# The product of attention weights and values of eight tiles: one run of matmuls in place of two halves

### What does this kernel compute?

```python
x = _layernorm(x + gcn(x, adj, ...))                    # layer 0
x = _layernorm(x + attention1(x, ..., adj))             # layer 1
x = _layernorm(x + gru(x, adj, adj, ...))               # layer 2, three steps
x = _layernorm(x + attention3(x, adj, ...))             # layer 3

# attention, for each of 16 batches
attn = jnp.einsum('bhnd,bhmd->bhnm', q, k) * scale      # 512 x 512 for each head
attn = softmax(masked attn)
o = jnp.einsum('bhnm,bhmd->bhnd', attn, v)              # "values" in the kernel
```

### What was edited?

`PARTS` is 1 in place of 2. The loop over the parts adds one piece of an estimated 1.9 us in place of two of 1.05 us each; that piece waits, in the scheduler, for the eight copies and for `rsum`. In the program, the wait for `rsum` stays where it was, between the last matmul and the transposes of the factors. The matmuls are the same ones in the same order. Since the scheduler reads the pieces, the order of the rest of the program is laid out anew.

```diff
 SPARE = 8
 HI, LO = 0, 1
-PARTS = 2
+PARTS = 1
```

### What did one profiled run look like?

How to read it: one execution, slowest core, us unless ns; L and a number is a source line. 1 busy time by engine, 2 the same in 40 slices (tenths; PEclk the granted TensorE clock), 3 DMA queues, 4 the chain that set the end, 5 groups by cost and what they waited for, 6 DMA issues and landing times.

```text
span 2740.2 us, 52235 instructions
## 1 busy us (share of the span) xinstructions
PE 2617.4 (96%) x17448; PEld 2060.4 (75%) x17448; DVE 1990.4 (73%) x6107; ACT 1923.1 (70%) x4278; POOL 722.0 (26%) x1065
## 2 busy tenths in 40 slices
PE   4999999999999999999999999999999999999997
PEld 3777777787777878777777777878777787777775
DVE  5767858767687785867778687685867868665776
ACT  3757857768586685868758587685957758674776
POOL 1222331321413222132231413223132321323211
PEclk8999999999999999999999999999999999999999
DMA  3312202122131221302122121221212112021122
GB/s 111 70 24 47 47 26 60 25 62 47 29 67 29 47 47 39 70 17 62 32 52 58 35 52 40 47 47 33 66 28 57 38 45 64 16 47 24 31 49 61
DMA packets 85096, 126.79 MB, mean 46 GB/s; under 512 B 15265, under 2 KB 34145, under 8 KB 84833
## 3 DMA queue, kind: packets, MB, share of 16 engines
q1 hardware_dynamic: 84832, 123.47, 19.0%
HBM read 14.36 MB, written 8.39 MB: 8 GB/s over the span
## 4 chain that ended last, share of the span: by engine, by line
PE 86%; DVE 5%; ACT 4%; issue 3%; POOL 1%; SPq 1%; DMA 0%; DVEq 0%; ACTq 0%; POOLq 0%
PE bank L1174 17%; PE bank L1175 16%; PE bank L1176 16%; PE bank L1233 15%; PE bank L1248 9%; PE bank L1225 7%; ACT probs L741 2%; PE bank L1253 2%; PE bank L1216 1%; PE bank L1286 1%; PE bank L1193 1%; ACT PT L751 1%; DVE PT L993 1%; SPq L568 1%; POOL feat L678 1%
## 5 line engine op out<-in xcount | busy, mean ns | idle before, releaser
L741 ACT ACTIVATE probs<-probs,few 128x512 f32<-128x512 f32 x1024 | 731.1, 717 | 83.9 <-DVE few L981 78.9
L981 DVE CUSTOM_DVE_ANT_0 probs<-bank,mask 128x512 f32<-128x512 f32 x1024 | 682.5, 687 | 82.9 <-issue 63.1
L1233 PE MATMUL bank<-ident,probs 128*128 128x128 f32 x4096 | 608.9, 275 | 31.6 <-ACT probs L741 24.9
L1233 PEld LDWEIGHTS bank<-ident,probs 128*128 128x128 f32 x4096 | 484.3, 141 | 142.2 <-issue 47.1
L751 ACT ACTIVATE PT<-bank 128x512 f32<-128x512 f32 x634 | 368.3, 594 | 116.6 <-PE bank L1233 56.2
L1225 PE MATMUL bank<-stack 96*128 96x512 f32 x1024 | 443.0, 457 | 0.7 <-DVE few L981 0.4
L993 DVE COPY PT<-bank 128x512 f32<-128x512 f32 x390 | 265.3, 687 | 85.1 <-PE bank L1233 61.0
L1248 PE MATMUL bank<-PT,vh 128*32 128x256 f32 x4096 | 260.7, 386 | 12.2 <-DVE PT L993 4.5
L1174 PE MATMUL bank<-feat,W 128*128 128x512 f32 x640 | 261.9, 409 | 2.6 <-POOL feat L678 2.2
L661 POOL TENSOR_TENSOR feat<-o,feat 128x256 fp32r<-128x256 f32 x128 | 94.9, 741 | 610.3 <-ACT feat L764 610.1
L1176 PE MATMUL bank<-feat,W 128*128 128x512 f32 x640 | 252.8, 395 | 0.0
(11 more groups left out here) (117 smaller groups left out, 5081.5 us busy)
## 6 DMA issues: line engine op xcount, KB each, us to landing
stack<-qk SPq DMA_DIRECT2D x768, 128.0 KB, 2.4
res<-in_x_dram SPq DMA_DIRECT2D x16, 512.0 KB, 3.8
out_dram<-res SPq DMA_DIRECT2D x16, 512.0 KB, 2.9
PT<-in_adj_dram SPq DMA_DIRECT2D x1, 1024.0 KB, 5.4
PT<-in_L_gnn_w_w_dram SPq DMA_DIRECT2D x2, 512.0 KB, 6.7
raw<-in_L_gnn_w_qkv_dram SPq DMA_DIRECT2D x1, 768.0 KB, 9.7
vh<-in_L_gnn_w_w_dram SPq DMA_DIRECT2D x1, 512.0 KB, 8.0
res<-in_L_gnn_u_w_dram SPq DMA_DIRECT2D x2, 256.0 KB, 7.9
```

The lines of the kernel that those rows point to most:

```text
L741: k = act.activation(p, p, ACT.Exp, bias=least[:, t % P_RING:t % P_RING + 1], scale=-1.0, accum_out=sums[:, grp % 2, q * HG + h:q * HG + h ...
L981: k = dve.tensor_tensor_reduce(out=probs[:, t % P_RING, :], in0=place("scores", t)[:, :], in1=mask[:, half * QT + q, :], scale=1.0, scalar ...
L1233: k = pe.transpose(place("transpose", t)[:, m * P:(m + 1) * P], probs[:, t % P_RING, m * P:(m + 1) * P], ident[:, :])
```

### How fast was the old version?

| | before |
|---|---|
| measured, median of 3 | 2742.77 us |
| profiled execution, its own time | 2742.29 us |
| span of the profile | 2740.2 us |
| mean granted TensorE clock | 0.987 |
| PE busy | 2617.4 us (96%) |
| DVE busy | 1990.4 us (73%) |
| ACT busy | 1923.1 us (70%) |
| POOL busy | 722.0 us (26%) |

### What happened to the run time?

The edit saved 1.2% of the run time.

The changed kernel takes 2710.09 us (median of 4 runs, 2709.78 to 2712.10); the kernel before took 2743.05 us beside it (4 runs, 2742.54 to 2743.79). The ratio is 0.9881, with a 95% interval of 0.9864 to 0.9898: 33 us or 1.2% faster. Forecast were 2731 us, 12 us faster, with 2712 to 2753 us as the range.

What follows compares the result with a forecast made beforehand. TensorE (PE), busy 96% of the span, was taken as the bound. 64 broken groups at 0.33 us gave 21 us; nearly half was taken off, leaving about 12 us faster: 2731 us, range 2712 to 2753 us.

Steps and rivals of the forecast that it cites:

- a break costs PE time: In the values' matmuls on PE: a group whose halves stand apart costs about 0.33 us more than a whole one.
- 0.16 us a group: In the values' matmuls: two halves of 1.01 us take 2.02 us, a whole group 1.86 us, 0.16 us less.
- 64 broken groups: In PE's order: half of the groups read from 1424 to 1518 us were broken, taken as 64 of 128.
- 0.17 us for going into a half: On PE: eight transposes before a half hold it for 0.96 us, eight before scores 0.79 us, 0.17 us more.
- 21 us of it: Over the whole kernel: 64 broken groups at 0.33 us each give an estimated gain of 21 us.
- nearly half of the 21 us: Taken off for the piece's later start in the scheduler's model and the new order, leaving about 12 us faster.
- The trace doesn't tell: Said of the effect of laying the whole order anew; part of the reason for taking off nearly half of 21 us.
- The strongest way to the other side: Late values delay the next group's copies and the softmax stream: some 11 us slower, 2754 us; slower by over 0.2%: 0.25.

### Why the prediction had the right direction and the wrong size

The main cause of the 33 us is that the scheduler laid the whole program in another order; running the values in one piece gained next to nothing by itself. Two comparisons show it. With the order of the kernel before kept, and the halves joined, the time was 2739.48 us (ratio 0.9992, interval 0.9983 to 1.0001) or 2747.39 us, by the place at which they were joined: no gain. The changed kernel runs every group whole too, in the new order, and took 2710.09 us, 29 us less than the better of these. With the halves kept, 53 groups still broken, and only the scheduler's estimate of a half changed from 1.05 to 0.95 us, the kernel took 2690.50 us, 51 us less than before and some 20 us less than the changed kernel.

Step by step:

- That a break costs PE time was right, as far as it lies in the matmuls. The prediction had 0.16 us a group there; over the 51 groups that were broken that is 8 us, and the values' matmuls were busy for 12.6 us less after the change (260.7 to 248.1). It had guessed 64 broken groups, from a stretch that it read as half broken; 3 of the 8 groups there are broken. The Trainium skill, "TensorEngine Tiling (Array Packing)", section "Key Properties", says that a change of the tiling mode drains the engine. The trace fits it, in that the values' matmuls, with weights of 32 columns, took 1.01 us for a half and 1.86 us for a whole group; no run shows that a drain is the reason. The other part of the price, 0.17 us for going into a half, did not show: with the halves joined in the old order PE's whole busy time fell by 10.5 or 6.1 us, less than that of the values' matmuls alone (11.5 or 10.5 us).
- That this time would come off the end, 21 us of it, was wrong, and is the first step that failed. It rested on PE being busy for 96% of the span, read as PE being the only limit. With the halves joined in the old order at the place of the first half, PE was busy for 10.5 us less and idle for 7.0 us more, and the span shrank by 3.5 us. With them joined at the place of the second half, the wait of the next tile's transposes for `exp` rose from 24.9 to 32.4 us. The pieces behind a break were not ready any sooner; the first half had been filling their wait.
- That the new order, with the later start of the whole piece, costs something, so that nearly half of the 21 us should be taken off, was wrong in size and in sign, and is the step that put the forecast furthest off: a loss of some 9 us was allowed for, and with every group whole the new order took 29 us less than the old one (2739.48 to 2710.09 us). "The trace doesn't tell" was true, but the term is the largest of all. Five orders that differ only in how a group's values are cut and priced took 2690.50, 2710.09, 2717.93, 2720.39 and some 2742 us: 51 us between the fastest and the slowest. The kernel before was the slowest of the five. Whole pieces are not better by themselves: the two orders with whole pieces took 2710.09 and 2717.93 us, the three with halves 2690.50, 2720.39 and some 2742 us. That the direction came out as forecast is therefore luck in good part: the reason given for it gained nothing in the old order.
- The strongest way to the other side, values that end late and hold up the next group's copies, did not come about in the changed kernel. PE's idle time before the values' matmuls fell from 12.2 to 4.5 us, and the wait of the tiles' transposes for `exp` stayed at 24.9 and 24.3 us.

What the orders differ in can be seen in part. In the kernel before, PE ran dry near 708, 1369, 2032 and 2482 us, for three waits of about 1.6 us each in the case of 1369 us, and the granted clock fell to means of 0.57 to 0.74 there. The changed kernel shows two such deeper places (near 1028 and 1686 us), the fastest order none between 150 and 2640 us. In that stretch of 2490 us PE started 16076 matmuls before the change, 16313 after it, and 16485 in the fastest order. But dry places are not the whole of it: in the fastest order PE's idle time fell by 30.4 us and its busy time by 20.0 us, in the changed kernel idle time by 3.0 and busy time by 30.7 us. Of this busy time 12.6 us are the values'; what made the rest shorter is not shown. The mean clock does not account for it: it was 0.990 in the profiled execution of the changed kernel and 0.987 or 0.988 in its other three, which took 2709.78 to 2712.10 us, against 0.987 in the profiled execution before.

What stays open is how the 33 us divide between fewer breaks and the rest of the new order. The two can't be added: joining gave nothing in the old order, while breaks put back into the new order at 97 groups cost 48 us (2758.01 us, slower than the kernel before), but that run also moved 97 pieces out of the place where the order had been laid for them. What the fastest order would take with its halves joined was not measured.

### What carries over to other kernels?

When a program's order is laid by a scheduler from estimated durations, a change of one piece is a new draw for the whole program. Here the draw was worth up to 51 us of 2742 us, while the change in the old order was worth between 2 us faster and 6 us slower. So the local effect should be tried in the old order, and the draw by re-pricing the old pieces, before either is believed. Time saved on an engine that is 96% busy is a gain only as far as what follows on it is ready sooner: here 10.5 us of saved busy time shortened the span by 3.5 us.

### What did the runs show of the hardware that had not been expected?

The lower level of PE's granted clock (1.2 in place of 2.4 GHz) isn't met at the start of the program alone. In the kernel before, waits of 1.65, 1.55 and 1.67 us in a row at 1369 us were followed by matmuls of 512 columns that started about 0.42 us apart and lasted 0.63 us by the profile, in place of 0.23 and 0.40 us. So this dry place was paid for twice, once as the wait and once in the work behind it.
